# Graph layer: the selection matmuls moved to the end of TensorE's step, two pairs ahead, in two banks

### What is the reference?

```python
edge_index = jnp.stack([src, dst])
h = jnp.maximum(_layernorm(x, axis=-1), 0.0)
# _L0_gnn_ref(h, edge_index, edge_attr, ...)
e_feat = jnp.concatenate([h[src], h[dst], edge_attr], axis=-1)   # 96 wide
v = jax.nn.relu(e_feat @ W1 + b1) @ W2 + b2                      # 96 -> 64 -> 32
x_cand = jax.ops.segment_max(v, dst, num_segments=12500)
x = x + jnp.maximum(x_cand, h)
```

### What does the change do?

TensorE's step becomes: turned ends of `v-2`, features of `v`, picked ends of `v-2`, second layer of `v-1`, first layer of pair `v` itself, and last the selections of pair `v+2` (both chunks), where before the step did those of pair `v+1`. The two chunks of a pair are summed into two banks in turn, so a selection waits for VectorE's reading of the chunk before the last. The bank for it comes from the turned ends, which now go into the bank of the second layer's values. VectorE splits the ends behind the first `take_selected`, takes the second chunk right after it, and writes the one-hot of groups three pairs ahead instead of two. GpSimd's waits at its positions 9 and 11 name other events.

```diff
--- before.py
+++ after.py
@@ -167,18 +167,18 @@
         ps_feat = pb("ps_feat")
         ps_hid = pb("ps_hid", (P, 2, 4 * P))
         ps_val = pb("ps_val")
-        ps_turned = pb("ps_turned")
         ps_picked = pb("ps_picked")
         ps_iota = pb("ps_iota")
-        ps_spare = pb("ps_spare")
-        ps_flag = ps_turned[:, 2 * P:3 * P]
-        ps_sel = ps_spare[:, 0:SN]
-        ps_made = [ps_val, ps_spare]
-        end_bank = [ps_feat[:], ps_hid[:, 0, :], ps_turned[:], ps_picked[:]]
+        ps_spare = [pb(f"ps_spare{n}") for n in range(2)]
+        ps_turned = ps_val
+        ps_flag = ps_picked[:, 2 * P:3 * P]
+        ps_sel = [bank[:, 0:SN] for bank in ps_spare]
+        ps_made = [ps_val, ps_spare[0]]
+        end_bank = [ps_feat[:], ps_hid[:, 0, :], ps_hid[:, 1, :], ps_picked[:]]
         ps_place = ps_iota[:, 0:WIN]
         iota_view = ps_place.unsqueeze(1).broadcast_to([P, TWO * COLS, WIN])
         key_place = ps_iota[:, WIN:WIN + SG]
-        fin_bank = [ps_feat[:], ps_hid[:, 0, :], ps_val[:], ps_spare[:]]
+        fin_bank = [ps_feat[:], ps_hid[:, 0, :], ps_val[:], ps_spare[0][:]]
 
         PIECES = [(0, FULLP // 16 * 16), (FULLP // 16 * 16, FULLP)]
 
@@ -479,9 +479,9 @@
                 elif n == 6:
                     pool.wait_ge(S["sel_ready"], i * IDX + TWO * v + 3)
                 elif n == 9:
-                    pool.wait_ge(S["hots_made"], i * UNROLL + v + 3)
-                elif n == 11:
                     pool.wait_ge(S["sel_ready"], i * IDX + TWO * v + 4)
+                elif n == 11 and (not known(i) or v >= 2):
+                    pool.wait_ge(S["best_half"], i * UNROLL + v - 1)
                 else:
                     return
                 pool.sem_inc(S["followed"], 1)
@@ -582,11 +582,11 @@
 
             def select(i, c):
                 pe.wait_ge(S["hots_made"], i * UP + c // TWO + 1)
-                if not known(i) or c > 0:
-                    pe.wait_ge(S["sel_step"], i * UNROLL + c)
+                if not known(i) or c >= TWO:
+                    pe.wait_ge(S["sel_step"], i * UNROLL + c - 1)
                 for g in range(SG):
                     for half in range(2):
-                        mm = pe.matmul(ps_sel, key_hot[:, c // TWO % 2, g, P * (c % TWO):P * (c % TWO) + P],
+                        mm = pe.matmul(ps_sel[c % TWO], key_hot[:, c // TWO % 2, g, P * (c % TWO):P * (c % TWO) + P],
                                        table[half][:, g, :], start=(g == 0 and half == 0),
                                        stop=(g == SG - 1 and half == 1))
                 mm.then_inc(S["sel_sum"], 1)
@@ -612,8 +612,6 @@
                 mm.then_inc(S["val_sum"], 1)
 
             def turn_ends(i, v):
-                if not later(i, v):
-                    pe.wait_ge(S["check_step"], 7)
                 pe.wait_ge(S["run_ready"], i * UP + v + 1)
 
                 for c in range(wide(i, v)):
@@ -623,6 +621,8 @@
                 mm.then_inc(S["ends_turned"], 1)
 
             def pick_ends(i, v):
+                if not later(i, v):
+                    pe.wait_ge(S["check_step"], 7)
                 pe.wait_ge(S["ends_split"], i * UP + v + 1)
 
                 for c in range(wide(i, v)):
@@ -634,19 +634,17 @@
                 mm.then_inc(S["pick_ready"], 1)
 
             def step(i, v):
-                if later(i, v):
-                    first_layer(i, v - 1)
                 if later(i, v - 1):
                     turn_ends(i, v - 2)
                 turn_features(i, v)
-                if is_chunk(i, TWO * v + 2):
-                    select(i, TWO * v + 2)
+                if later(i, v - 1):
+                    pick_ends(i, v - 2)
                 if later(i, v):
                     second_layer(i, v - 1)
-                if later(i, v - 1):
-                    pick_ends(i, v - 2)
-                if is_chunk(i, TWO * v + 3):
-                    select(i, TWO * v + 3)
+                first_layer(i, v)
+                for c in range(TWO * v + 2 * TWO, TWO * v + 3 * TWO):
+                    if is_chunk(i, c):
+                        select(i, c)
 
             def turn_worst():
                 pe.wait_ge(S["worst_ready"], 1)
@@ -655,13 +653,12 @@
             for par in range(2):
                 pe.wait_ge(s_term_out[par], (TG + 1 - par) // 2)
             pe.wait_ge(S["table_ready"], 2)
-            for c in range(TWO):
+            for c in range(2 * TWO):
                 select(0, c)
             steps(pe, step, {1: turn_worst})
-            first_layer(0, NP - 1)
             turn_ends(0, NP - 2)
+            pick_ends(0, NP - 2)
             second_layer(0, NP - 1)
-            pick_ends(0, NP - 2)
             turn_ends(0, NP - 1)
             pick_ends(0, NP - 1)
 
@@ -971,14 +968,14 @@
                     ALU.is_equal).then_inc(S["hots_made"], 1)
 
             def take_selected(i, c):
-                if known(i) and c % TWO:
-                    dve.wait_ge(S["sel_ready"], c)
+                if c % TWO or known(i) and c > 0:
+                    dve.wait_ge(S["sel_ready"], i * UNROLL + c)
                 dve.wait_ge(S["sel_sum"], i * UNROLL + c + 1)
                 nc.vector.scalar_tensor_tensor(
                     out=sel_tmp[:].rearrange("p (f a) -> p f a", a=SA),
                     in0=off_place[:].unsqueeze(1).broadcast_to([P, D, SA]),
                     scalar=offset[:, bass.ds(i * UNROLL + c, 1)],
-                    in1=ps_sel.rearrange("p (f a) -> p f a", a=SA),
+                    in1=ps_sel[c % TWO].rearrange("p (f a) -> p f a", a=SA),
                     op0=ALU.is_equal, op1=ALU.mult).then_inc(S["sel_step"], 1)
                 dve.wait_ge(S["sel_step"], i * UNROLL + c + 1)
                 nc.vector.tensor_reduce(feat[:, c % UNROLL, GK, :], sel_tmp[:].rearrange("p (f a) -> p f a", a=SA),
@@ -1021,16 +1018,17 @@
                 if later(i, v - 1):
                     scan(i, v - 2)
                     place_ends(i, v - 2)
-                    split_ends(i, v - 2)
                 place_edges(i, v)
                 if is_chunk(i, TWO * v + 2):
                     take_selected(i, TWO * v + 2)
-                if is_chunk(i, TWO * v + 4):
-                    place_keys(i, v + 2)
+                if later(i, v - 1):
+                    split_ends(i, v - 2)
+                if is_chunk(i, TWO * v + 3):
+                    take_selected(i, TWO * v + 3)
+                if is_chunk(i, TWO * v + 6):
+                    place_keys(i, v + 3)
                 if later(i, v - 1):
                     keep_best(i, v - 2)
-                if is_chunk(i, TWO * v + 3):
-                    take_selected(i, TWO * v + 3)
                 if known(i) and v == 1:
                     dve.wait_ge(S["term_stored"], 16 * (1 + len(h_parts)))
                     nc.vector.memset(term_stage, 0.0).then_inc(S["best_zero"], 1)
@@ -1049,6 +1047,7 @@
                 place_keys(0, v)
             for c in range(TWO):
                 take_selected(0, c)
+            place_keys(0, 2)
             steps(dve, step, {1: check})
             scan(0, NP - 2)
             place_ends(0, NP - 2)
```

### Where does the old version spend its time?

How to read it: one execution, slowest core, us unless ns; L and a number is a source line. 1 busy time by engine, 2 the same in 40 slices (tenths; PEclk the granted TensorE clock), 3 DMA queues, 4 the chain that set the end, 5 groups by cost and what they waited for, 6 DMA issues and landing times.

```text
span 3712.5 us, 43285 instructions
## 1 busy us (share of the span) xinstructions
PE 2719.1 (73%) x11492; PEld 1940.3 (52%) x11492; DVE 2084.9 (56%) x3562; ACT 740.2 (20%) x1058; POOL 2731.1 (74%) x2852
## 2 busy tenths in 40 slices
PE   2678777777787777777877778777777787787776
PEld 1455555555555555555555555555555555555554
DVE  8455555565555555655555556555565565555655
ACT  5122122121211221212212111122121111221211
POOL 5477777777777777777777777777777777777774
PEclk9788888888888888988888889888898888888888
DMA  5433333233332332323323333333233333333322
GB/s 145 116 68 68 63 68 67 64 67 63 68 66 62 68 67 64 66 63 67 67 62 68 63 67 66 63 66 67 63 67 63 69 66 63 67 67 63 67 59 36
DMA packets 245595, 252.34 MB, mean 68 GB/s; under 512 B 83264, under 2 KB 199478, under 8 KB 239112
## 3 DMA queue, kind: packets, MB, share of 16 engines
q10 hardware_dynamic: 20790, 103.55, 11.4%
q0 software_dynamic: 90784, 46.48, 11.1%
q1 hardware_dynamic: 133938, 101.54, 9.6%
HBM read 239.86 MB, written 11.52 MB: 68 GB/s over the span
## 4 chain that ended last, share of the span: by engine, by line
POOL 48%; issue 18%; PE 15%; DMA 11%; DVE 6%; SPq 1%; POOLq 1%; DVEq 1%; ACT 0%
POOL feat L499 47%; DMA feat<-h_rows,idx 10%; PE ps_spare L589 10%; DVE key_hot L966 1%; PE ps_feat L556 1%; DVE sel_tmp L977 1%; DVE feat L984 1%; PE ps_hid L599 1%; PE ps_hid L601 1%; PE ps_picked L631 1%; PE ps_val L610 1%; DVE feat_t L902 1%; DVE best L1014 0%; DVEq L1008 0%; PE ps_turned L622 0%
## 5 line engine op out<-in xcount | busy, mean ns | idle before, releaser
L499 POOL DMA_INDIRECT feat<-h_rows,idx x2821 | 2714.3, 962 | 935.5 <-issue 826.5
L589 PE MATMUL ps_spare<-table,key_hot 128*128 128x448 f32 x5642 | 1416.4, 408 | 30.9 <-DVE key_hot L966 23.3
L589 PEld LDWEIGHTS ps_spare<-table,key_hot 128*128 128x128 f32 x5642 | 1186.4, 216 | 137.9 <-issue 32.7
L977 DVE SCALAR_TENSOR_TENSOR sel_tmp<-off_place,offset,ps_spare 128x448 f32<-128x448 f32 x403 | 274.3, 681 | 1211.9 <-PE ps_spare L589 1208.9
L556 PE MATMUL ps_feat<-ident,feat 128*128 128x128 f32 x806 | 171.2, 318 | 862.1 <-DMA feat<-h_rows,idx 860.4
L556 PEld LDWEIGHTS ps_feat<-ident,feat 128*128 128x128 f32 x806 | 100.8, 156 | 890.7 <-DMA feat<-h_rows,idx 887.0
L741 ACT ACTIVATE hidden<-ps_hid,b_col 128x1024 f32<-128x1024 f32 x202 | 224.8, 1113 | 1372.0 <-PE ps_hid L601 1372.0
L966 DVE TENSOR_TENSOR key_hot<-dst_rows,ps_iota 128x1792 fp32r<-128x1792 f32 x202 | 406.1, 2011 | 21.1 <-DMA dst_rows<-key_rows 21.1
L601 PE MATMUL ps_hid<-edge_hot,term_ring 128*128 128x512 f32 x806 | 411.5, 592 | 0.0
L599 PE MATMUL ps_hid<-feat_t,w_blk 128*128 128x512 f32 x806 | 411.3, 592 | 0.0
L760 ACT COPY feat_t<-ps_feat 64x512 f32<-64x512 f32 x404 | 234.4, 580 | 871.7 <-PE ps_feat L556 869.3
(11 more groups left out here) (125 smaller groups left out, 794.3 us busy)
## 6 DMA issues: line engine op xcount, KB each, us to landing
dst_rows<-loc_rows ACTq DMA_DIRECT2D x98, 512.0 KB
feat_t<-attr_rows_in ACTq DMA_DIRECT2D x98, 512.0 KB
feat<-h_rows,idx POOLq DMA_INDIRECT x2821, 3.4
dst_rows<-key_rows SPq DMA_DIRECT2D x101, 256.0 KB, 3.3
term_ring<-term_rows SPq DMA_DIRECT2D x404, 64.0 KB
dst_rows<-keep_rows SPq DMA_DIRECT2D x100, 256.0 KB
term_rows<-best SPq DMA_DIRECT2D x3, 1792.0 KB
idx<-src_cols_in SPq DMA_DIRECT2D x51, 32.0 KB
```

The lines of the kernel that those rows point to most:

```text
L499: nc.gpsimd.indirect_dma_start(feat[:, slot, k, :], None, h_dram, bass.IndirectOffsetOnAxis(ap=idx[:, c % IDX, k:k + 1].bitcast(U32), axis=0),
L589: mm = pe.matmul(ps_sel, key_hot[:, c // TWO % 2, g, P * (c % TWO):P * (c % TWO) + P], table[half][:, g, :], start=(g == 0 and half == 0), ...
L977: nc.vector.scalar_tensor_tensor(out=sel_tmp[:].rearrange("p (f a) -> p f a", a=SA), in0=off_place[:].unsqueeze(1).broadcast_to([P, D, SA] ...
```

### How fast was the old version?

| what | value |
|---|---|
| median of three runs | 3709.9 us |
| the profiled execution, its span | 3714.37 us, 3712.5 us |
| GpSimd busy | 2731.1 us (74%), 2852 instructions |
| TensorE matmul busy, weight loads | 2719.1 us (73%), 1940.3 us (52%) |
| VectorE busy | 2084.9 us (56%) |
| ScalarE busy | 740.2 us (20%) |
| granted TensorE clock, share of full speed | 0.869 |
| selection matmuls, 5642 | 1416.4 us busy |
| gathers, 2821 | 2714.3 us busy, mean 962 ns |

### What was predicted before the run?

GpSimd issuing gathers was taken to bound the kernel. With nothing gained in the loop and about the same contention loss, the sum was 3709.9 - 1 = 3709 us, range 3688 to 3729 us.

### What happened to the run time?

Change in run time: +0.56%.

The changed kernel takes 3728.3 us in the median of eight runs (3726.0 to 3733.8), the kernel before beside it 3709.4 us (3705.2 to 3712.1): a ratio of 1.0056, with a 95% interval of 1.0045 to 1.0067, or 18.9 us slower.

What follows compares the result with a forecast made beforehand.

Steps and rivals of the forecast that it cites:

- what bounds the kernel: Whole span: GpSimd issuing 2821 gathers, 0.94 us each plus 0.30 us idle; in the steady stretch 1.264 us each.
- the new order buys nothing in the loop: Loop: TensorE has room, GpSimd's new waits ask for events that stay early, so the change gains nothing there.
- the tail: Behind the last gather: some 50 us remain, of which 2 us were expected to go either way.
- All of it shortens chains that already end before GpSimd asks for them: Loop: moved selections, earlier first layer and looser handovers of TensorE and VectorE shorten only chains GpSimd doesn't wait for.
- the 56.4 us for the first edge tile: Before the loop: GpSimd's wait for the edge tile, whose inputs come by DMA; two more selections run beneath it.
- the meeting of the edge write with the gathers: Loop: gathers starting beside VectorE's one-hot edge write lengthen, 0.21 us a pair, 42 us over 202 pairs; about the same likeliest.
- the slower end: Loop: edge write meets a gather's start in every pair, 101 us in place of 42, 3769 us; slower by over 0.2%: 0.23.

### Why was the prediction wrong?

**Right: what bounds the kernel.** GpSimd issues 2821 gathers at 1.25 us each (0.94 us and an idle 0.30), and none of TensorE's new order speeds that up. Between 1000 and 2000 us there are 791 gathers in the old kernel and 792 in the new. That the new order buys nothing in the loop held, and so did the tail: from the last gather's start to the end 53.5 us before and 52.1 after, where 2 us either way were allowed.

**Wrong: "All of it shortens chains that already end before GpSimd asks for them".** By this step the new order could cost nothing but contention. It failed, and it is the main cause of the measured time. The change has one part that makes a demand earlier and not a chain shorter: VectorE writes the one-hot of groups three pairs ahead in place of two. In the loop no wait of GpSimd comes of it. At the start the key rows of pair 4 (the fifth), from which that one-hot is made, are issued at 153.3 us, behind all the start-up loads on the same queue, and land at 172.3 us. The old order asked for them at 168.2 us, the new one at 147.8. VectorE stood 24.5 us, and since it works in order, the scan behind that one-hot, which GpSimd waits for before its fifth pair, came at 181.1 us in place of 158.9. GpSimd stood 16.6 us and had nothing to win it back from: behind the first 200 us it is never idle for more than 0.31 us at a time. With the key rows' load moved ahead of the second batch of start-up loads that wait was gone and the changed kernel took 3714.6 us against 3709.0 for the kernel before beside it, so 13.3 of the 18.9 us were gone; the same edit in the old kernel left it at 3708.7 us. With the lead put back to two pairs the changed kernel took 3716.5 us. With the lead of three pairs alone, in the old kernel, GpSimd stood 8.4 us at the same place and the kernel was 5.0 us slower.

The kernel before had shown it. GpSimd's first gather of pair 4 started at 160.23 us, 0.1 us behind the end of the scan, so the chain into it had no slack; and the key rows that are wanted at 168.23 us were issued only at 153.48. The prediction looked at the start for one wait alone, the 56.4 us for the first edge tile. It said rightly that two more selections would run beneath it: the wait was 57.8 us after. It didn't follow VectorE's order of work on to the fourth pair.

**Right mechanism, unsized: the meeting of the edge write with the gathers.** Gathers that start beside VectorE's write of the one-hot of edges take longer. The prediction put this at 42 us and expected it to stay about the same, with no sign given. Its 0.015 us a gather is rounded up: a mean of 0.960 us in the loop less the median of 0.947 us gives 0.013, or 36 us, and the trace has 31.4 us behind the first 200 us. The page shows 5.4 us more of gathers in the changed kernel (2719.7 us against 2714.3), and between old and new orders on one chip 5 to 12 us more. With one wait of 2.3 us at the start, for an edge tile, this covers the 5.6 us that remain when the key rows come in time; with the lead put back to two pairs, where 7.5 us remain, there is no such wait. That such meetings cost GpSimd time was shown by lengthening the write from 0.75 to 1.22 us, as a comparison of two operands: both kernels lost some 62 to 66 us. That they are what sets the two orders apart is likely, not shown: the gap was 11.5 us with the longer write, but too few runs stand behind it. In single executions, gathers that were already under way when the write began lost 13.4 to 18.9 us in the three kernels with the new order and 6.2 and 7.7 us in two with the old; the old order with the lead of three pairs lost 13.5 us there, and less on gathers that began under the write. Why the new order meets the gathers worse is open; no run held the orders fixed and moved the write alone.

**Luck: the range.** The measured 3728.3 us lies just inside 3688 to 3729 us. But the sum pointed to 3709 us, a time within 0.2% of the kernel before was held likeliest (0.50), and 0.56% slower was measured; and the slower end was meant for more meetings with the edge write, up to one in every pair (3769 us). What filled it was mostly a wait that the prediction didn't have.

**The reading of an idle time.** Rows that name VectorE or TensorE as the releaser of a 0.30 us gap look like no wait at all, for the gap is as long as any other. One of them can mean that the release came just in time, with nothing to spare. The one at 160.23 us was the warning.

The Trainium skill, "SBUF — State Buffer", section "Who interferes with whom", says that VectorE and GpSimd share one pair of ports, and that an instruction of VectorE with two inputs in SBUF contends with a GpSimd instruction that reads SBUF. The trace agrees: a gather beside the two-operand edge write took 1.97 us, one beside a one-hot with an operand in PSUM 0.94 us. The same section infers that `tensor_tensor` doesn't stall the building of DMA descriptors, since it takes only the read half of that pair. Here that held for gathers that were under way when the two-operand write began (0.94 us) and not for those that began under it; 60 us and more were lost so, and the measurement decides.

### What carries over to other kernels?

When a change makes an engine work further ahead, look up for each input of that work when it was issued and when it lands, first of all in the first steps, where loads queue up behind one another; a wait of an in-order engine delays everything behind it, also what has nothing to do with that input. If one engine bounds the whole span, it pays for its waits at the start as well (here 16.3 us more than its usual gap; with that wait gone 13.3 us came back, beside a new wait of 2.3 us): list its waits by the slack of what releases them, and treat a release that comes just as it is asked for as critical. With gathers issued by GpSimd, find in the trace which instructions of VectorE the long gathers overlap, keep those short and few, and compare the summed length of the gathers between two orders, not only their waits.

### What did the runs show of the hardware?

- A load of key rows lands 3.3 us behind its issue in the median of the kernel before. The one issued near 153 us took 13.2 us there, 10.6 us in the old order with the lead of three pairs, and 19.0 us in the changed kernel; in the changed kernel with the early load, the one moved to 129.8 us took 8.3 us and the next, issued at 153.9 us, 20.3 us. What holds them up there was not tried.
- A comparison of 1024 columns with bf16 input took 0.75 us with a scalar for each partition and 1.22 us with the scalar broadcast as a second operand. All 807 gathers in eight traces that began at least 0.12 us after the start of such a write and 0.2 us or more before its end ended 0.80 to 0.82 us after its end. The write can be held up too: 65 of 197 short ones in the kernel before took over 0.78 us, up to 0.98.
- A gather already under way is held by one form and not by the other: 315 of 315 that began 0.12 to 0.455 us ahead of the write with a scalar were lengthened, to at most 1.33 us, and 0 of 87 ahead of the two-operand write.
- A gather that started 0.02 us after the edge write took 0.95 us, one that started 0.18 us after it 1.38 us: how the two meet decides, to within a tenth of a microsecond.
- The longest gather of the kernel before, 5.27 us at 44.00 us, began under a two-operand instruction of VectorE on SBUF tiles (42.79 us, 5.65 us long) and ended 0.83 us behind its end. A reduction in SBUF (0.62 us) and a one-hot with an operand in PSUM (2.01 us) lengthened no gather of the loop, before or after the change.
